# Reciprocal square roots by Newton steps on VectorE, and a per-tile variance block in the feed-forward norms

**Trace summary.** The page is one execution under the profiler, slowest core; times in us unless marked ns, Lnnn a source line. Parts: engine busy times, 40 slices in busy tenths (PEclk is TensorE's granted clock), DMA queues, the critical chain, the costliest instruction groups (busy, mean ns, idle before and its releaser), DMA issues. The chain is left out here.

```text
span 1764.9 us, 37023 instructions
## 1 busy us (share of the span) xinstructions
PE 1499.3 (85%) x14368; PEld 613.8 (35%) x14376; DVE 1345.6 (76%) x1941; ACT 1160.4 (66%) x2324; POOL 313.5 (18%) x672
## 2 busy tenths in 40 slices
PE   3479999999999798569955899999999999998655
PEld 2245555555554443334430222222222222313323
DVE  4758888888885445744477899999999999934766
ACT  4428888888886222432240899999999999865353
POOL 4402232222221000200020021121211212210000
PEclk9659999999997899769975899999999999957878
DMA  4331111111210100230004011110110111001000
GB/s 95 116 100 35 40 42 37 36 40 47 60 48 6 51 0 1 35 65 9 1 14 59 13 33 26 27 32 24 32 28 25 45 37 42 23 4 51 24 0 24
DMA packets 103315, 62.90 MB, mean 36 GB/s; under 512 B 73408, under 2 KB 79632, under 8 KB 103152
## 3 DMA queue, kind: packets, MB, share of 16 engines
q1 hardware_dynamic: 91760, 52.73, 11.8%
q0 software_dynamic: 9808, 6.66, 1.9%
q10 hardware_dynamic: 1584, 1.26, 0.3%
HBM read 39.84 MB, written 19.92 MB: 34 GB/s over the span
## 5 line engine op out<-in xcount | busy, mean ns | idle before, releaser
L928 DVE TENSOR_REDUCE negm<-wide 128x1 f32<-128x1024 f32 (+3 forms) x896 | 942.2, 1107 | 108.8 <-PE wide L1118 81.0
L686 ACT ACTIVATE Pr<-bank 128x512 f32<-128x512 f32 (+3 forms) x1792 | 895.0, 554 | 134.1 <-PE bank L1170 67.0
L1192 PE MATMUL bank<-Pr,Vop 128*32 128x256 f32 (+1 forms) x6912 | 561.9, 386 | 25.7 <-ACT cst L694 25.5
L1138 PE MATMUL wide<-Kop,Qop 48*128 48x512 bf16 (+3 forms) x1792 | 527.1, 373 | 46.6 <-DVE negm L928 39.3
L1170 PE MATMUL bank<-Qop,Kop 51*128 51x512 bf16 (+3 forms) x1984 | 548.4, 350 | 18.7 <-ACT Pr L686 11.6
L1170 PEld LDWEIGHTS bank<-Qop,Kop 51*128 51x128 bf16 x1984 | 139.3, 94 | 353.4 <-ACT Pr L686 273.0
L1192 PEld LDWEIGHTS bank<-Pr,Vop 128*32 128x32 f32 x6912 | 143.8, 109 | 271.2 <-issue 135.1
L571 POOL DMA_DIRECT2D ctxT<-cst x256 | 140.2, 560 | 188.3 <-ACT cst L694 186.8
L1138 PEld LDWEIGHTS wide<-Kop,Qop 48*128 48x128 bf16 x1792 | 118.8, 94 | 91.7 <-DVE negm L928 65.7
L541 POOL TENSOR_TENSOR mp<-negm,nought 128x16 bf16<-128x16 f32 x64 | 13.8, 215 | 722.5 <-DVE negm L928 722.5
L1118 PE MATMUL bank<-corner,corner_eye 64*128 64x64 bf16 x1024 | 110.2, 192 | 0.0
(11 more groups left out here) (214 smaller groups left out, 1413.6 us busy)
## 6 DMA issues: line engine op xcount, KB each, us to landing
ctxT<-cst POOLq DMA_DIRECT2D x256, 18.0 KB, 2.1
scr_0q<-parts SPq DMA_DIRECT2D x4, 768.0 KB, 3.9
scr_0k<-parts SPq DMA_DIRECT2D x4, 768.0 KB, 5.3
Qop<-scr_0q SPq DMA_DIRECT2D x64, 48.0 KB
Kop<-scr_0k SPq DMA_DIRECT2D x64, 48.0 KB
parts<-ctxT SPq DMA_DIRECT2D x12, 256.0 KB, 3.3
parts<-rden SPq DMA_DIRECT2D x12, 256.0 KB, 3.5
scr_1q<-parts SPq DMA_DIRECT2D x64, 48.0 KB, 2.2
```

The costliest lines, as they stand in the source:

```text
L686: act.activation(by_head(Pr[kt % 4])[:, a, c:c + n], at.bank[e][:, 0:n], ACT.Exp)\
L928: dve.tensor_reduce(negm[u % 2][:, heads[0]:heads[-1] + 1, qt], src, AX.X, ALU.max, negate=True)\
L1138: last = pe.matmul(w[:, 0:m], Qop[u][rows, tok(qt)], Kop[u][rows, c:c + m], start=True, stop=not diag)
L1192: last = pe.matmul(pv[32 * k:32 * k + 32, lo * P:hi * P], Vop[u][:, kt, a, :], by_head(Pr[kt % 4])[:, a, c:c + (hi - lo) * P], start=kt == ...
```

**Starting point.**

- median of 3 runs: 1766.75 us (1762.44 to 1767.39)
- time of the profiled execution, its span: 1766.75 us, 1764.9 us
- TensorE matmul busy: 1499.3 us, 85%
- VectorE busy: 1345.6 us, 76%
- ScalarE busy: 1160.4 us, 66%
- mean granted TensorE clock: 0.9
- stretch of 980 to 1590 us (second attention): TensorE, VectorE, ScalarE busy: 596, 575, 573 us
- stretch of 1590 to 1765 us (round 0's blocks, round 1's norms and blocks): TensorE, VectorE, ScalarE busy: 113, 110, 77 us

**Reference program.**

```python
def _layernorm(x, axis=-1, eps=1e-05):
    m = jnp.mean(x, axis=axis, keepdims=True)
    v = jnp.var(x, axis=axis, keepdims=True)
    return (x - m) / jnp.sqrt(v + eps)

def _L1_ffn_ref(x, ...):
    h = x
    for blk in range(3):
        i0, i1 = (2 * blk, 2 * blk + 1)
        y = _qlora_linear(h, qweights[i0], scales[i0], biases[i0], lora_a[i0], lora_b[i0])
        y = _layernorm(y, ln_gamma[blk], ln_beta[blk])      # with gain and bias
        y = jax.nn.gelu(y, approximate=False)
        y = _qlora_linear(y, qweights[i1], scales[i1], biases[i1], lora_a[i1], lora_b[i1])
        h = y + h
    return h

x = x + _layernorm(_L0_attn_ref(_layernorm(x), ...))        # causal, 16 heads
x = x + _layernorm(_L0_ffn_ref(_layernorm(x), ...))         # 16 experts, top 2, one shared
x = x + _layernorm(_L1_attn_ref(_layernorm(x), ...))        # not causal
x = x + _layernorm(_L1_ffn_ref(_layernorm(x), ...))
```

**Change tried.** In `norm`, ScalarE's square root and VectorE's reciprocal give way to a first guess from the bits of `var` (shift, and subtract from a constant) and three Newton steps, all on VectorE on 128x16; eps is added with the scaling by 1/128. The square roots leave ScalarE's streams, those in the attentions too. In the feed-forward blocks the variances go tile by tile into one 128x128 block: tile j's 128 tokens fill rows 8j to 8j+7 through a weight matrix that is 1/128 in eight columns and zero elsewhere, and 16 matmuls of 128 columns add up in one bank region. VectorE makes the roots of the 128x128 block by the same steps, and 16 matmuls of 128 columns spread them.

```diff
+ROOT_BITS = float(0x5F3759DF)
+ROOT_STEPS = 3
+TR = P // RT
...
 # norm (VectorE)
-                link(dve.tensor_scalar(v1[:], m2[:], 1.0 / D, None, ALU.mult))
+                link(dve.tensor_scalar(v1[:], m2[:], 1.0 / D, EPS, ALU.mult, ALU.add))
                 link(dve.tensor_tensor(mdif[:], mdif[:], mdif[:], ALU.mult))
                 linked()
-                dve.scalar_tensor_tensor(var[:], mdif[:], 0.25, v1[:], ALU.mult, ALU.add).then_inc(nm.var_ready.handle, 1)
-                dve.wait_ge(nm.sd_ready.handle, nm.sd_ready.at(it, 1))
-                link(dve.reciprocal(rstd[:], sd[:]))
+                link(dve.scalar_tensor_tensor(var[:], mdif[:], 0.25, v1[:], ALU.mult, ALU.add))
                 linked()
+                link(dve.tensor_scalar(halved[:], var[:].bitcast(i32), 1, None, ALU.logical_shift_right))
+                link(dve.tensor_scalar(m2[:], var[:], -0.5, None, ALU.mult))
+                linked()
+                link(dve.tensor_scalar(rstd[:].bitcast(i32), halved[:], -1.0, ROOT_BITS, ALU.mult, ALU.add))
+                linked()
+                for _ in range(ROOT_STEPS):
+                    link(dve.tensor_tensor(v1[:], rstd[:], rstd[:], ALU.mult))
+                    linked()
+                    link(dve.tensor_tensor(v1[:], v1[:], m2[:], ALU.mult))
+                    linked()
+                    link(dve.scalar_tensor_tensor(rstd[:], v1[:], 1.5, rstd[:], ALU.add, ALU.mult))
+                    linked()
                 link(dve.scalar_tensor_tensor(nmr[:], msum[:], -0.5, rstd[:], ALU.mult, ALU.mult))
...
 # norm (ScalarE), and attention_exp's two roots
-                deviation(act, nm, it)
...
-                        if (p, kt) in norms:
-                            deviation(act, norms[p, kt], 0)
...
+            def reciprocal_root(dve, src, chain, it, before):
...
+                link(dve.tensor_scalar(fvar[:], src, EPS, None, ALU.add))
+                linked()
+                link(dve.tensor_scalar(fbits[:], fvar[:].bitcast(i32), 1, None, ALU.logical_shift_right))
+                link(dve.tensor_scalar(fneg[:], fvar[:], -0.5, None, ALU.mult))
+                linked()
+                link(dve.tensor_scalar(froot[:].bitcast(i32), fbits[:], -1.0, ROOT_BITS, ALU.mult, ALU.add))
+                linked()
+                for _ in range(ROOT_STEPS):
+                    link(dve.tensor_tensor(fsqr[:], froot[:], froot[:], ALU.mult))
+                    linked()
+                    link(dve.tensor_tensor(fsqr[:], fsqr[:], fneg[:], ALU.mult))
+                    linked()
+                    link(dve.scalar_tensor_tensor(froot[:], fsqr[:], 1.5, froot[:], ALU.add, ALU.mult))
+                    linked()
...
 # feed-forward block, ScalarE
-                    act.wait_ge(f_var.handle, f_var.at(it, k + 1))
-                    act.activation(sdc, bank[4], ACT.Sqrt, bias=eps_col[:]).then_inc(f_sd.handle, 1)
...
 # feed-forward block, VectorE
+            for c, n, v in ((0, P - TR, 0.0), (P - TR, TR, 1.0 / D), (P, P - TR, 0.0)):
+                dve.memset(rows_of[:, c:c + n], v)
...
-                    dve.wait_ge(f_sd.handle, f_sd.at(it, k + 1))
-                    for half in (slice(0, CW // 2), slice(CW // 2, CW)):
-                        dve.reciprocal(rsc[:, half], sdc[:, half]).then_inc(f_rs.handle, 1)
+                    dve.wait_ge(f_var.handle, f_var.at(it, k + 1))
+                    reciprocal_root(dve, bank[4][:, 0:P], f_root, it, k * ROOT_CHAIN)
...
 # feed-forward block, TensorE
                     for u in range(CH):
                         pe.wait_ge(f_sq.handle, ev(f_sq, k, u))
-                        last = pe.matmul(bank[4][u * q:(u + 1) * q, :], mean_mat[:, 0:q], sq[:, cols(u)], start=True, stop=True,
-                                         tile_position=(0, u * q))
+                        for j in range(4 * u, 4 * u + 4):
+                            last = pe.matmul(bank[4][:, 0:P], rows_of[:, P - (j + 1) * TR:2 * P - (j + 1) * TR], sq[:, tok(j)],
+                                             start=j == 0, stop=j == RT - 1)
                     last.then_inc(f_var.handle, 1)
-                    for h, half in enumerate((slice(0, CW // 2), slice(CW // 2, CW))):
-                        pe.wait_ge(f_rs.handle, f_rs.at(it, 2 * k + h + 1))
-                        for u in range(CH):
-
-                            last = pe.matmul(bank[u][:, half], ident[:, u * q:u * q + 1].to_broadcast([P, P]), rsc[:, half],
+                    pe.wait_ge(f_root.handle, f_root.at(it, (k + 1) * ROOT_CHAIN))
+                    for u in range(CH):
+                        for j in range(4 * u, 4 * u + 4):
+                            last = pe.matmul(bank[u][:, inchunk(j)], ident[:, j * TR:j * TR + 1].to_broadcast([P, P]), froot[:],
                                              start=True, stop=True)
-                            if h:
-                                last.then_inc(f_spread.handle, 1)
+                        last.then_inc(f_spread.handle, 1)
```

More of the change, by code:

```diff
@@ L90, in stack_kernel @@
         eps_col = sb("eps_col", [P, 1])
+        rows_of = sb("rows_of", [P, 2 * P - TR])
+        fvar, fneg, fsqr, froot = (sb(n, [P, P]) for n in ("fvar", "fneg", "fsqr", "froot"))
+        fbits = sb("fbits", [P, P], i32)
         WT = sb("WT", [P, 8, P])
@@ L113, in stack_kernel @@
         st = sb("st", [P, RT, 6])
-        msum, mdif, m2, v1, var, sd, rstd, nmr = (
-            sb(n, [P, RT]) for n in ("msum", "mdif", "m2", "v1", "var", "sd", "rstd", "nmr"))
+        msum, mdif, m2, v1, var, rstd, nmr = (
+            sb(n, [P, RT]) for n in ("msum", "mdif", "m2", "v1", "var", "rstd", "nmr"))
+        halved = sb("halved", [P, RT], i32)
         bears_act = sb("bears_act", [P, 1])
@@ L162, in stack_kernel @@
         sq = Pr[1][:].rearrange("p a b -> p (a b)")
-        sdc, rsc = Pr[2][:, 0, :], Pr[2][:, 1, :]
         gl = Pr[3][:].rearrange("p a b -> p (a b)")
@@ L199, in __init__ @@
             def __init__(s, name):
-                s.chain = signal(f"{name}_chain", RT + 7)
-                s.var_ready = signal(f"{name}_var")
-                s.sd_ready = signal(f"{name}_sd")
+                s.chain = signal(f"{name}_chain", RT + 10 + 3 * ROOT_STEPS)
                 s.done = [signal(f"{name}_done_{by}", HALF) for by in ("dve", "act")]
@@ L336, in stack_kernel @@
         f_yc = signal("f_yc", NC)
-        f_sd = signal("f_sd", NB)
         f_spread = signal("f_spread", NC)
-        f_rs = signal("f_rs", 2 * NB)
+        ROOT_CHAIN = 4 + 3 * ROOT_STEPS
+        f_root = signal("f_root", NB * ROOT_CHAIN)
         f_yn = signal("f_yn", NC)
@@ L642, in _ @@
             act.activation(bq_scaled[:], bqkv[:, 0:1], ACT.Copy, scale=SCALE).then_inc(wT_copied.handle, 1)
-            def deviation(act, nm, it):
-                act.wait_ge(nm.var_ready.handle, nm.var_ready.at(it, 1))
-                act.activation(sd[:], var[:], ACT.Sqrt, bias=eps_col[:]).then_inc(nm.sd_ready.handle, 1)
             def norm(act, nm, it, src, dst):
-                deviation(act, nm, it)
                 act.wait_ge(nm.chain.handle, nm.chain.at(it + 1, 0))
@@ L668, in values_copy, with attention_exp @@
                     .then_inc(sem.handle, 1)
-            def attention_exp(act, at, norms):
+            def attention_exp(act, at):
                 def maxima_copy(n, s):
@@ L743, in _ @@
             act.activation(bias_mean[:], bank[7][:, 2 * P:2 * P + NB], ACT.Copy).then_inc(ffn_t_copied.handle, 1)
-            attention_exp(act, at1, {(PAIRS - 2, 3): pj1.norm, (PAIRS - 1, 3): nM})
+            attention_exp(act, at1)
             for it in range(ROUNDS):
@@ L779, in _ @@
                     last.then_inc(s_first.handle, 1)
-            attention_exp(act, at2, {(PAIRS - 2, 3): pj2.norm, (PAIRS - 1, 3): nF})
+            attention_exp(act, at2)
             for it in range(ROUNDS):
@@ L864, in norm, with link, linked @@
                         .then_inc(nm.done[j // HALF].handle, 1)
+            def reciprocal_root(dve, src, chain, it, before):
+                chained = [before]
+                def link(ins):
+                    chained[0] += 1
+                    ins.then_inc(chain.handle, 1)
+                def linked():
+                    dve.wait_ge(chain.handle, chain.at(it, chained[0]))
+                link(dve.tensor_scalar(fvar[:], src, EPS, None, ALU.add))
[12 more added lines that the diff above has]
+                    linked()
+                assert chained[0] == before + ROOT_CHAIN
             def add_branch(dve, nm, added, it):
@@ L1384, in _ @@
                 for k in range(NB):
-                    q = P // CH
                     for u in range(CH):
                         pe.wait_ge(f_sq.handle, ev(f_sq, k, u))
-                        last = pe.matmul(bank[4][u * q:(u + 1) * q, :], mean_mat[:, 0:q], sq[:, cols(u)], start=True, stop=True,
-                                         tile_position=(0, u * q))
+                        for j in range(4 * u, 4 * u + 4):
```

(13 more changed lines are left out.)

**Effect.** Slower: a run takes 0.73% more time than it did.

The changed kernel takes 1777.35 us (median of 13 runs, 1770.73 to 1782.46) against 1765.17 us before (13 runs, 1759.96 to 1768.00). The ratio is 1.0073, 95% interval 1.0059 to 1.0086: slower by 0.7%, some 12 us. 1805 us with a range of 1794 to 1817 was forecast. The 13 times of the changed kernel follow the mean granted clock of each run, from 1770.73 us at 0.913 to 1782.46 us at 0.904. Its profiled execution took 1781.93 us, 4.6 us above the median.

What follows compares the result with a forecast made beforehand. The prediction took the change to act in serial stages, with TensorE waiting around twelve norms and six blocks run in turn; +20.4, +22 and -4 us summed to +38 us, giving 1805 us, between 1794 and 1817.

Steps and rivals of the forecast that it cites:

- The step that failed: Attentions' last pairs: four square roots no longer change ScalarE's table twice at 1.28 us; 1 us each given back, -4 us.
- 10 us as the most: Strongest way to a time not slower: the attentions get back the full price of eight table changes, 10 us.
- The norms' chain: Twelve norms between stages: thirteen dependent VectorE steps take 2.75 us against 1.05, +1.7 us each, +20.4 us.
- The blocks' step: Six feed-forward blocks in the last stage: variance +2.0, root +1.35, spread +0.3 us, +3.7 us each, +22 us.
- a spread longer by 0.3 us: Feed-forward block: 32 records at 3.9 us of full clock and the same slow stretch make about 5.7 against 5.4 us.
- The full-width weights: Feed-forward blocks, strongest way to not slower: spread stays at full clock, -1.8 us a block, which leaves +11 us.
- the terms +20, +22 and -4: Twelve norms between stages +20.4 us, six feed-forward blocks +22 us, four square roots leaving the attentions -4 us.
- the third: Four square roots leaving the attentions' last pairs, counted at 1 us each, -4 us.

**Why the forecast of +38 us was wrong where +12 us was measured.**

The main cause of the measured time: the change costs some 45 us (29.6 us with Newton roots in the twelve norms that stand between stages, 15.0 us with the new feed-forward blocks), and most of it comes back, 21.6 us in one place, because a square root on ScalarE no longer stands between the exponentials of the second attention's last pairs. With one such root put back, read by nobody, the changed kernel went from 1777.4 to 1803.8 us.

The step that failed was the size given to that return. The forecast counted four roots with two table loads of 1.28 us each, took ScalarE's idle time between exponentials for slack, and allowed 1 us each, 4 us in all, with 10 us as the most. Alone, taking the four roots out of the attentions made the kernel before 34.7 us faster (a median of 1732.6 against 1767.3 us; 32 us by the ratio of the two sets of runs). By the traces, 22.6 us came at the end of the second attention and 8.8 us in the first attention. The forecast priced the stop, and left out what the stop does to TensorE: in the kernel before TensorE idled for 2.50 us behind the first of the second attention's two roots, and its granted clock then stood at 0.50, 1.2 GHz, for the 48 us to the attention's end. There the groups of two exponentials came every 1.97 us; in the changed kernel, at full clock, every 1.11 us. The 24 groups behind that root took 46.1 us, the second root's stop included, and the same 24 took 27.2 us in the changed kernel. These 18.9 us and the first stop's 2.9 us account for the 21.6 us by which the tail, from the second attention's last maximum to the end of its work, shrank (72.5 to 50.9 us).

The sign that was misread lay in the trace of before. ScalarE's 0.77 to 0.89 us of idling between groups in the last pair was no reserve that swallows stops: it was the half-speed TensorE, already slowed by the root of the pair before. The forecast took the state behind the damage for the normal one. The granted clock would have shown it: 0.50 in that stretch, 1.00 until 30 us earlier, ahead of the first root. The forecast looked at the clock in the feed-forward blocks alone.

That it is the stop of the table loads: with a copy in place of each root, at the same places and with the same wait for VectorE, the kernel took 1782.8 us and kept the full clock in the tail; with the roots, 1803.8 us. That one stop is enough: one root gave the same time as four. Whether a stop as long without a load would do the same was not run. The Trainium skill's page "TensorE: Matmul & The Clock Gate" says under "What's actually happening" that a gate sets the clock by how busy the array has been; the trace agrees in the fall behind the idle gap. The page also has a busy array return to full clock. In the changed kernel's feed-forward block it did, some 3 us after the fall; in the tail with one root the rows differ, with TensorE's records filling 10.0 us of every 10 at a clock of 0.50, and they decide. What makes the two places differ stays open. So does a fall to half clock near the end of the first attention in the changed kernel, with no table load ahead of it.

The norms' chain was sized right. Thirteen dependent VectorE steps on 128x16 at about 0.21 us made 2.80 us from the variances to the first scaled tile, where the square root on ScalarE and a reciprocal had needed 1.05: +1.75 us against +1.7 forecast, 21 us for the twelve norms that stand between stages. Putting Newton roots into these twelve as well cost 29.6 us in the time. By the traces 13.1 us fell to the stages with six of them, between the two attentions, and 8.6 us to those with four, behind the second, about 2.2 us each, and 3.2 us to the first attention, whose end then ran at half clock. What lies above 1.75 us a norm was not traced to a cause.

The blocks' step was high: +22 us forecast, +15 us measured with the blocks' part of the change alone (+18 us by the ratio), and 17.6 us in the last stage of its trace. In one block the 32 records of the variance took 3.7 us against 1.9, the root 4.0 against 2.75, and the spread stayed at about 5.5 us. The forecast had 3.9 us, 4.1 us and a spread longer by 0.3 us, so each term was somewhat oversized. The full-width weights did not keep the clock up: TensorE still idled 4.0 us ahead of the spread, and the granted clock fell to 0.50 in its middle.

So the terms +20, +22 and -4 measured as +29.6, +15 and -34.7: the third was eight to nine times too small. The three add to +10 us where the whole change measured +12; each is uncertain by some 3 us, as the ratios show beside the medians.

**What to carry to other kernels.**

Before pricing a short stop of one engine, look at who is fed by it, and at TensorE's granted clock ahead of the stop and behind it: a 2.8 us stop of ScalarE cost 21 us of the second attention's tail here (50.9 to 71.8 us), because the clock did not come back until the stage ended. Idle time between instructions is slack only if the engine that ends it runs at its normal speed; compare the stretch with one at full clock before calling it a reserve. When a change mixes parts, time each alone: the Newton roots in the four norms beside the attentions were worth 35 us, and the rest of the change took it all back and 10 to 12 us more.

**What the runs showed that was not expected.**

- TensorE stayed at a granted clock of 0.50 while its records filled all of 1570 to 1590 us (10.00 of 10.00 us busy, 52 and 51 records) in the changed kernel with one idle square root put back; it did not return to 1.00 before the attention was over. In the feed-forward block of the changed kernel it came back after some 3 us, with TensorE's records filling that stretch too (1.80 of 1.80 and 2.50 of 2.50 us busy). What would bring it back in the tail was not tried.
- One square root and four cost the same (1803.82 and 1803.77 us). The second attention's tail, where the kernel with four has a second stop, took 71.8 and 71.9 us: once the clock was down there, a further stop was free.
- These two kernels run the same instructions from the experts to the second attention's last maximum, and took 960.0 us (four roots) and 965.9 us (one) for them. A stage difference of a few us in one trace each is not yet an effect of the change.
- A root among exponentials needs a table load on either side, and the root starts at the end of its load (1559.37 + 1.28 us, start at 1560.66): the stop is two loads of 1.28 us and the instruction, 2.8 us, with nothing else between.
